# Turning the normalised chunks with a transposing DMA in a retention and FFN layer

### What does this kernel compute?

```python
# x: (2, 8192, 1024) float32; 16 heads of 64
xn = layernorm(x)
Q, K, V = (heads(xn @ W + b) for W, b in ((Wq, bq), (Wk, bk), (Wv, bv)))
scores = Q @ K.T / sqrt(64)
retained = (scores * decay_mask) @ V            # 0.99 ** (i - j) for i >= j
normed = layernorm(retained) * gamma + beta
s = normed * sigmoid(xn @ Wg + bg) @ Wo + bo
g = silu(gelu(xn @ w1 + b1) @ w2 + b2)
return x + s * g
```

### Which lines change?

Chunk 0 is turned as before: eight TensorE transposes into a PSUM bank and a ScalarE copy into `xnT`. Chunks 1 to 15 are turned by one transposing DMA each, from `xnb` to `xnT`, that SyncE issues once the chunk is normalised; it has a semaphore of its own. The next normalisation into `xnb` waits for that DMA, and so does K of the chunk. K's first half now also waits for V of the chunk before.

```diff
@@ sp_prog
         for i in range(NC + 2):
+            if i + 1 < NC:
+                c = i + 1
+                e.wait_ge(a_xn, c + 1)
+                e.dma_start(out=xnT3[:, :, 128 * c:128 * c + 128], in_=xnb, transpose=True
+                            ).then_inc(l_xt, 16)
             if i + 3 < NC:
-                e.wait_ge(a_xn, i + 2)
                 x_chunk(i + 3)
@@ act_prog
         def xnorm(c):
             a.wait_ge(d_ln, c + 1)
-            if c >= 1:
-                a.wait_ge(p_xt, c)
+            if c == 1:
+                a.wait_ge(p_xt, 1)
+            elif c >= 2:
+                a.wait_ge(l_xt, 16 * (c - 1))
...
         Q(0, 1)
-        xT(1)
         KT(0)
...
             Q(i, 1)
-            if i + 1 < NC:
-                xT(i + 1)
             KT(i)
@@ pe_prog
         def K(c):
-            t.wait_ge(a_xt, c + 1)
+            if c == 0:
+                t.wait_ge(a_xt, 1)
+            else:
+                t.wait_ge(l_xt, 16 * c)
             for ns in range(2):
                 if c == 0:
                     t.wait_ge(l_wk, 16)
-                elif ns == 1:
+                elif ns == 0:
+                    t.wait_ge(d_v, 2 * c)
+                else:
                     t.wait_ge(a_kt, 2 * c)
...
         Q(0, 1)
-        xT(1)
         KT(0)
...
             retained(a, 3)
-            if i + 1 < NC:
-                xT(i + 1)
             KT(i)
```

More of the change, by code:

```diff
@@ L184, in build_nc @@
     l_x0 = SEM("xpre_first_in")
+    l_xt = SEM("xnT_turned")
     l_xs = [SEM("xseg0_in"), SEM("xseg1_in")]
@@ L901, in xT @@
             t.wait_ge(a_xn, c + 1)
[L903 to L906, removed]
+            t.wait_ge(d_zs, 2)
             k = ringb[slot(c - 1, U_XT)]
```

### What did one profiled run look like?

How to read it: one execution, slowest core, us unless ns; L and a number is a source line. 1 busy time by engine, 2 the same in 40 slices (tenths; PEclk the granted TensorE clock), 3 DMA queues, 4 the chain that set the end, 5 groups by cost and what they waited for, 6 DMA issues and landing times.

```text
span 942.7 us, 16126 instructions; the slowest of 8 cores (930.9 to 942.7 us)
## 1 busy us (share of the span) xinstructions
PE 880.8 (93%) x5956; PEld 469.8 (50%) x5956; DVE 409.9 (43%) x846; ACT 318.0 (34%) x503; POOL 129.2 (14%) x79
## 2 busy tenths in 40 slices
PE   1574999999999999999998999999999999999997
PEld 0232646666666666666643444444444444444443
DVE  4752435777777777776660014300342004310143
ACT  1252203445555545455542410143102421033210
POOL 0000100244333333443230000000000000000000
PEclk9777999999999999999998999999999999999999
DMA  8369299743554454333277613400233003310132
GB/s 266 142 155 181 67 169 230 161 91 91 106 114 96 94 123 100 92 68 82 55 253 258 249 34 104 130 2 1 67 111 91 1 1 100 114 54 1 33 103 90
DMA packets 24557, 100.80 MB, mean 107 GB/s; under 512 B 2720, under 2 KB 2848, under 8 KB 19872
## 3 DMA queue, kind: packets, MB, share of 16 engines
q1 hardware_dynamic: 21168, 69.88, 22.6%
q0 software_dynamic: 3312, 29.89, 17.8%
HBM read 110.76 MB, written 31.46 MB: 151 GB/s over the span
## 4 chain that ended last, share of the span: by engine, by line
PE 86%; DMA 6%; DVE 3%; issue 2%; ACT 1%; POOL 0%; DVEq 0%; SPq 0%; ACTq 0%; POOLq 0%
PE ring L832 53%; PE psc L832 16%; PE pR L832 15%; DMA AB<-xpre 3%; DMA s_scr<-EB 2%; DVE bnst L444 1%; PE ring L1021 1%; DMA cS<-cst 1%; PE ring L909 1%; ACT WGO L741 1%; DMA HB<-xpre 1%; PE ring L978 1%; DVE bnst L448 1%; ACT W L741 0%; POOL EB L349 0%
## 5 line engine op out<-in xcount | busy, mean ns | idle before, releaser
L832 PE MATMUL ring<-xnT,W 128*128 128x128 bf16 (+1 forms) x1792 | 231.5, 289 | 4.5 <-ACT EB L719 4.5
L832 PEld LDWEIGHTS ring<-xnT,W 128*128 128x128 bf16 x1792 | 134.1, 98 | 97.7 <-issue 8.6
L729 ACT ACTIVATE HB<-ring,cS 128x512 bf16<-128x512 f32 x128 | 87.8, 687 | 127.7 <-PE ring L832 127.7
L646 DVE TENSOR_TENSOR EB<-psc,EB 128x512 f32<-128x512 f32 x16 | 11.1, 692 | 273.6 <-PE psc L832 273.6
L832 PE MATMUL ring<-W,xnT 128*128 128x512 bf16 x512 | 118.5, 379 | 2.2 <-ACT xnT L667 2.1
L827 ACT ACTIVATE EB<-EB 128x512 f32<-128x512 f32 x32 | 20.1, 630 | 204.6 <-DVE EB L646 204.6
L832 PEld LDWEIGHTS ring<-W,xnT 128*128 128x128 bf16 x512 | 49.1, 98 | 59.1 <-issue 3.4
L676 ACT ACTIVATE AB<-ring,cS 128x128 bf16<-128x128 f32 x128 | 36.5, 368 | 98.1 <-PE ring L832 98.1
L832 PE MATMUL ring<-WGO,xnT 128*128 128x512 bf16 x256 | 60.5, 379 | 0.0
L832 PE MATMUL psc<-WGO,HB 128*128 128x512 bf16 x256 | 57.9, 379 | 0.0
L832 PE MATMUL psc<-AB,HB 128*128 128x512 bf16 x256 | 57.9, 379 | 0.0
(11 more groups left out here) (153 smaller groups left out, 1043.6 us busy)
## 6 DMA issues: line engine op xcount, KB each, us to landing
HB<-xseg SPq DMA_DIRECT2D x16, 512.0 KB, 4.7
s_scr<-EB SPq DMA_DIRECT2D x16, 512.0 KB, 2.9
w2b<-w POOLq DMA_DIRECT2D x8, 1024.0 KB, 8.2
EB<-xseg SPq DMA_DIRECT2D x32, 256.0 KB, 3.5
EB<-s_scr SPq DMA_DIRECT2D x32, 256.0 KB, 3.7
out<-EB SPq DMA_DIRECT2D x32, 256.0 KB, 2.1
w1b<-w POOLq DMA_DIRECT2D x6, 1024.0 KB, 8.5
W<-w1b SPq DMA_DIRECT2D x1, 6144.0 KB, 23.7
```

The costliest lines, as they stand in the source:

```text
L646: v.tensor_tensor(z, bank[4 + q % 4], b2S[:, c0:c0 + 512], ALU.add).then_inc(d_z, 1)
L729: a.activation(HB[:, 512 * lt:512 * lt + 512], ring[hslot(k)][:, :], AF.Gelu, bias=cS[:, C_B1 + lt:C_B1 + lt + 1]).then_inc(a_h, 1)
L832: return t.matmul(o, l, r, start=start, stop=stop, skip_group_check=True)
```

### How fast was the old version?

| what | value |
|---|---|
| median of 3 runs | 943.91 us (943.68 to 944.58) |
| the profiled execution's own time | 944.28 us |
| its span, slowest core (all cores 930.9 to 942.7) | 942.7 us |
| TensorE (PE) busy | 880.8 us, 93% |
| VectorE (DVE) busy | 409.9 us, 43% |
| ScalarE (ACT) busy | 318.0 us, 34% |
| GpSimd (POOL) busy | 129.2 us, 14% |

### Faster or slower?

New time over old: 1.0094, so slower.

The kernel after the change takes 953.09 us (median of 4 runs, 952.20 to 954.16), against 944.25 us (4 runs, 943.68 to 945.02) for the kernel before in the same session. The ratio is 1.0094, with a 95% interval of 1.0076 to 1.0111: slower, and outside the range that was given. The span of the slowest core grew from 942.7 to 952.5 us. One run of experiment 1 took 1097.75 us, with one die at a granted clock of 0.81 to 0.84, and is left out of its ratio.

What follows compares the result with a forecast made beforehand. The prediction took TensorE to bound the chunks, at 20.98 us an iteration. Transposes 6.8 us plus copies 1.5 us made 8.3 us off 943.9; it forecast 935.8 us, range 933.0 to 942.5.

Steps and rivals of the forecast that it cites:

- 15 groups of transposes leave TensorE's path, 6.8 us: TensorE, chunks 1 to 15: eight transposes per chunk, 0.45 us, leave the path; 15 x 0.45 = 6.8 us saved.
- ScalarE's two copies at the start leave the path too and give 1.5 us more: ScalarE's copies before K of chunks 1 and 2, 1.04 and 0.91 us: 2.0 us at most, 1.5 counted.
- the sum: Whole kernel: savings on transposes and copies together take 8.3 us off 943.9 us.
- a 256 KB transfer has 17 us of room, and a tenth of the plain store's rate would do: From normalising to K one iteration later: 17 us of room; at a tenth of plain rate, about 15 us, fits.
- Contention with the weight loads at chunk 1 may cost a microsecond or two once.: At chunk 1, the transposing DMA meets the weight loads: perhaps a microsecond or two lost, once.
- the strongest way to the other side: Transposing DMAs at 25 us each: TensorE waits at every K, about 1,005 us; slower by over 0.2% had chance 0.17.

Runs made afterwards that it cites:

- experiment 1: Kernel after the change, but chunk 1 turned by TensorE and ScalarE as before, chunks 2 to 15 by DMA: 937.54 us against 943.53 before, ratio 0.9931.

### Why was the prediction wrong?

The main cause: the first of the 15 transposing DMAs, chunk 1's, runs while the weight loads fill the DMA queues, and it lands after 37.65 us where the median one lands after 3.8. TensorE stands 15.7 us for it before K of chunk 1 (K is the first projection that reads a turned chunk), and then runs K at the lower clock for 1.8 us more. That is more than the later iterations give back at 0.45 us each: 953.09 us against 944.25.

- Step: 15 groups of transposes leave TensorE's path, 6.8 us. Right. An iteration took 20.98 us before and takes 20.53 after, 0.45 us less, in a stretch in which TensorE never waits for a transposing DMA. With chunk 1 alone put back to TensorE the kernel took 937.5 us, 6.0 us under the kernel before (ratio 0.9914 to 0.9947). That no transfer was late there is in part luck: chunk 2's met the end of the weight loads, took 12.3 us and landed some 0.2 us before TensorE went on with it.
- Step: ScalarE's two copies at the start leave the path too and give 1.5 us more. Too large. In a kernel that held three weight loads back, three cores scarcely waited for a transposing DMA, or not at all. On them the chunks took 337.8 us against 344.9: 7.1 us less, 6.8 of it the transposes. The copies gave about 0.3 us, because other waits of TensorE took their place. The waits before, and those of core 6 of that kernel, which never waited for a transposing DMA (engine, line, releaser: us in total, times, longest):

```profile
PE ring L832 <- ACT xnT L667: 2.1, 2, 1.4
PE psc L832 <- DVE EB L584: 0.9, 1, 0.9
```

```profile
PE ring L837 <- ACT AB L698: 1.6, 2, 1.1
PE psc L837 <- DVE EB L590: 1.4, 2, 0.9
```

- Step: the sum. 8.3 us off 943.9 is 935.6, not the 935.8 that was forecast; nothing hangs on it.
- Step: a 256 KB transfer has 17 us of room, and a tenth of the plain store's rate would do. Right for chunks 2 to 15 here, which land after 3.0 to 4.7 us. The room was read from an iteration at 300 us and taken for all 15. Chunk 1 had more, 37.65 - 15.7 = some 22 us, and its transfer did not fit even so.
- Step: "Contention with the weight loads at chunk 1 may cost a microsecond or two once." This is the step that failed. It named the right transfer and what it would meet on the DMA engines, but gave the term no size from the profile: it cost 15.7 us of waiting and 1.8 us at the lower clock. The profile before could have warned. Its row of DMA shares by slices of 23.6 us reads 9 tenths or more in the two slices from 118 to 165 us, and the 2 MB load of `W1A`, issued at 144.53, landed 32.9 us later, at 177.4, 17 us after K of chunk 1 had started at 160.32:

```profile
DMA  8369299743554454333277613400233003310132
...
W1A<-w POOLq DMA_DIRECT2D x1, 2048.0 KB, 32.9
```

- Step: the strongest way to the other side is a transposing DMA so slow that every one misses its room, at about 1,005 us. Wrong mechanism. 14 of 15 were fast; not the rate of the turning but its small packets were the danger, and only where a bulk load is queued beside them.

That the packets are the cause was shown in three ways. In the trace the two queues move one packet each in turn (255 and 255 in 10 us), while in the 10 us before that (151 and 151) a weight packet carries 13.5 KB on average and one of the transposing DMA 256 bytes. A plain copy of the same 256 KB in rows of 2 KB, at the same place, landed in 11.5 us and the kernel took 938.5 us; the same copy in runs of 256 bytes landed in 38.0 us and the kernel took 952.3 us. With three weight loads held back, chunk 1's transfer landed after 12 us; the loads then met chunk 2's, which took 31.3 us on the slowest core, and the kernel took 954.8 us: the loss moves with the loads.

The Trainium skill, DMA: Bandwidth & Descriptors, section Queues, rings and completion order, states that engines take whole packets from their queues in turn; the counts above agree, as far as the profile's packets are those of the page. The Trainium skill, Advanced Engine Details and Errata, section X-Bar Transpose (TRN2), says that transposing DMAs are as fast as regular ones. The trace agrees roughly where no bulk load is in the way: the median 256 KB turned lands after 3.8 us, plain transfers of 256 KB in the FFN of the same kernel after 2.7 to 4.2 us. Beside the weight loads it holds against a plain copy in runs of 256 bytes (37.65 and 38.0 us) and not against one in rows of 2 KB (11.5 us).

Left open: whether all 15 transfers can be kept clear of the loads on every core at once. Three cores of one profile came close; it was not tried for all.

### What carries over to other kernels?

When a transfer moves onto the path, look at each of its instances, not at the median: here 14 of 15 landed in time and one decided the result. Cost a transfer that shares the DMA engines by its packets, not by its bytes. An estimate from this case is packets per engine times the length of one packet of the other queue: 8 x 1.08 = 9 us for the copy in 2 KB rows, which took 11.5. It ends when the other queue runs dry: 66 x 1.08 = 71 us for the transposing DMA, which landed after 37.65, half a microsecond after the last load. Small packets were cheap where no load was queued and starved beside a bulk load. Moving the bulk load helps only if the next transfer of small packets does not meet it. And a copy taken off the path is worth only the distance to the next wait behind it.

### What did the runs show of the hardware that was not expected?

- A transposing DMA of 256 KB makes 1,056 packets of about 256 bytes, each taking some 0.024 us of an engine. Beside packets of 13.5 KB and 1.08 us it got one turn for each of theirs, 2.3% of the engines' time.
- A plain copy in runs of 256 bytes does the same: 38.0 us, against 11.5 us in rows of 2 KB.
- Issuing a transposing DMA held SyncE's queue for 1.2 to 1.9 us, a plain 512 KB one in the same stage for 0.33 us (the store of s) to 0.81 us (the read of x).
- From chunk 2 on the transposing DMAs slowed no compute engine that shows: in the kernel after no engine waits for one again, and the iteration shortened by just the transposes removed, 0.45 us.
